# Attention with q, k and V as two scaled f16 halves in place of f32r and bf16 parts

## What was changed

q, k and V are kept as two f16 halves. So that they fit f16, powers of two are worked out on the chip: from the largest weights and biases at the start, and from the largest element of each batch's context in every pass. That maximum goes from a column in SBUF to DRAM and comes back spread over all partitions. The context is scaled in place, q through its weights, and the exponential, the bias and the output take the scales back. V has two parts in place of three, and k and q have buffers of their own for their parts.

```diff
-    VPARTS = 3
+    VPARTS = 2
...
-        k_stack_odd = sb("k_stack1", [P, H, S], F32R)
-        q_stack_odd = sb("q_stack1", [P, H, S], F32R)
+        k_stack_odd = sb("k_stack1", [P, H, S], F16)
+        q_stack_odd = sb("q_stack1", [P, H, S], F16)
...
-        parts = sb("parts", [P, C, 2, S], F32R)
+        parts_k = sb("parts_k", [P, C, 2, S], F16)
+        parts_q = sb("parts_q", [P, C, 2, S], F16)
...
-        v_sb = [sb(f"v_sb{i}", [P, T, H, VW], BF16) for i in range(2)]
+        v_sb = [sb(f"v_sb{i}", [P, T, H, VW], F16) for i in range(2)]
...
+            def save_context_maximum(b):
+                sp.wait_ge(cmax_ready, b + 1)
+                sp.dma_start(cmax_dram, cmax[:, :]).then_inc(cmax_saved, DMA_INC)
+
+            def spread_context_maximum(b):
+                sp.wait_ge(cmax_saved, DMA_INC * (b + 1))
+                sp.dma_start(cmax_all[:, :], cmax_dram.rearrange("p o -> o p").to_broadcast([P, P]))\
+                    .then_inc(cmax_in, DMA_INC)
...
                 if has(n):
-                    save(s, n, 0, 0, k_lo_ready, k_saved)
-                    save(s, n, 1, 0, k_lo_ready, k_saved)
+                    save(s, n, 0, 0, parts_k, k_lo_ready, k_saved)
+                    save(s, n, 1, 0, parts_k, k_lo_ready, k_saved)
+                if has(n + 1):
+                    save_context_maximum(s + 1)
+                    spread_context_maximum(s + 1)
...
                 nc.scalar.activation(probs_hi[u % 2][:, :, :].rearrange("p a t -> p (a t)"), st_bank[u % 2][:, :],
-                                     ACT.Exp, scale=SCALE)
+                                     ACT.Exp, bias=shift[:, 0:1], scale=exp_scale[:, n % 2:n % 2 + 1])
...
-            def values_2(b, n, j):
-                act.wait_ge(v_rest, 2 * b + j + 1)
-                nc.scalar.activation(value_part(n, j, 1), res[j][:, :].rearrange("p (h d) -> p h d", h=H),
-                                     ACT.Copy).then_inc(v2_ready, 1)
+            def context_hi(b, n, half):
+                cs = slice(half * C // 2, (half + 1) * C // 2)
+                if half == 0:
+                    act.wait_ge(scale_step, 5 * (b + 1))
+                    if n >= 2:
+                        act.wait_ge(v_psum, 2 * (b - 1))
+                nc.scalar.activation(ctx_hi[n % 2][:, cs, :], ctx_raw[:, cs, :], ACT.Copy, scale=ctx_scale[:, 0:1])
+                nc.scalar.activation(ctx_raw[:, cs, :], ctx_raw[:, cs, :], ACT.Copy, scale=ctx_scale[:, 0:1])\
+                    .then_inc(ctx_hi_ready, 1)
...
                     if k in (8, 11) and has(n + 1):
-                        cs = slice(0, C // 2) if k == 8 else slice(C // 2, C)
...
+                        context_hi(s + 1, n + 1, (k - 8) // 3)
...
+            def context_maximum(b):
+                dve.wait_ge(ctx_in, DMA_INC * (b + 1))
+                nc.vector.tensor_reduce(cmax[:, :], ctx_raw[:, :, :].rearrange("p c t -> p (c t)"), AX.X, ALU.max,
+                                        apply_absolute_value=True).then_inc(cmax_ready, 1)
+
+            def context_scale(b, n):
...
+                dve.wait_ge(cmax_in, DMA_INC * (b + 1))
+                nc.vector.tensor_reduce(ctx_top[:, :], cmax_all[:, :], AX.X, ALU.max).then_inc(scale_step, 1)
...
...
-            def values_rest(b, n, j):
+            def values_2(b, n, j):
                 dve.wait_ge(v1_ready, 2 * b + j + 1)
...
-                nc.vector.tensor_tensor(res[j][:, :].rearrange("p (h d) -> p h d", h=H),
-                                        acc[j][:, :].rearrange("p (h d) -> p h d", h=H), part,
-                                        ALU.subtract).then_inc(v_rest, 1)
-
-            def values_3(b, n, j):
-                dve.wait_ge(v2_ready, 2 * b + j + 1)
                 v = v_sb[n % 2][:, j, :, :]
-                nc.vector.tensor_tensor(v[:, :, 0:HD], res[j][:, :].rearrange("p (h d) -> p h d", h=H),
-                                        v[:, :, 2 * HD:3 * HD], ALU.subtract).then_inc(v_ready, 1)
+                nc.vector.tensor_tensor(v[:, :, 0:HD], acc[j][:, :].rearrange("p (h d) -> p h d", h=H),
+                                        v[:, :, HD:2 * HD], ALU.subtract).then_inc(v_ready, 1)
...
+                    if k == 4 and has(n + 1):
+                        context_maximum(s + 1)
+                    if k == 7 and has(n - 1):
+                        units(s - 1, n - 1)
+                    if (n, k) == (-1, 6):
+                        weight_bounds()
...
+                    if k == 7 and has(n + 1):
+                        context_scale(s + 1, n + 1)
```

More of the change, by code:

```diff
@@ L49, in attention_pass @@
     SROWS = KROWS + 2
-    SHIFT = 12 * math.log(2.0) / SCALE
+    SHIFT = 12 * math.log(2.0)
+    K_ROOM = 2.0 ** 13
+    Q_ROOM = 2.0 ** 9
+    MAX_UNIT = 2.0 ** 15
+    TINY = 1e-30
+    EXPONENT = 0x7F800000
     PAIRS = C // 2
@@ L69, in over @@
                 return {n: early.enter_context(nc.sbuf_tensor(f"{n}_raw", [P, C, D], F32)) for n in names}
-        raw = over("kqvo")
-        k_stack_odd = sb("k_stack1", [P, H, S], F32R)
-        q_stack_odd = sb("q_stack1", [P, H, S], F32R)
+        raw = over("kq")
+        k_stack_odd = sb("k_stack1", [P, H, S], F16)
+        q_stack_odd = sb("q_stack1", [P, H, S], F16)
+        raw |= {n: sb(f"{n}_raw", [P, C, D], F32) for n in "vo"}
         mix_raw = over(("mix_k", "mix_r", "mix_v"))
@@ L92, in attention_pass @@
         ctx_raw = sb("ctx_raw", [P, C, S], F32)
-        v_sb = [sb(f"v_sb{i}", [P, T, H, VW], BF16) for i in range(2)]
+        largest = sb("largest", [P, 5], F32)
+        top = sb("top", [P, 5], F32)
+        inv_top = sb("inv_top", [P, 1], F32)
+        k_bound = sb("k_bound", [P, 2], F32)
+        q_unit = sb("q_unit", [P, 1], F32)
+        q_scale = sb("q_scale", [P, 1], F32)
+        exp_unit = sb("exp_unit", [P, 1], F32)
+        v_unit = sb("v_unit", [P, 1], F32)
+        v_scale = sb("v_scale", [P, 1], F32)
+        shift = sb("shift", [P, 1], F32)
+        cmax = sb("cmax", [P, 1], F32)
+        cmax_all = sb("cmax_all", [P, P], F32)
+        ctx_top = sb("ctx_top", [P, 1], F32)
+        ctx_unit = sb("ctx_unit", [P, 2], F32)
+        ctx_scale = sb("ctx_scale", [P, 1], F32)
+        bk_scaled = sb("bk_scaled", [P, C], F32)
+        exp_scale = sb("exp_scale", [P, 2], F32)
+        o_unit = sb("o_unit", [P, 2], F32)
+        v_sb = [sb(f"v_sb{i}", [P, T, H, VW], F16) for i in range(2)]
         row_max = sb("row_max", [P, H, T], F32)
-        max_row = sb("max_row", [H * T, 2, P], F32R)
+        max_row = sb("max_row", [H * T, 2, P], F16)
         probs = sb("probs", [P, T, S], F32)
@@ L153, in attention_pass @@
         v1_ready = sem("v1_ready")
-        v_rest = sem("v_rest")
-        v2_ready = sem("v2_ready")
         v_ready = sem("v_ready")
+        largest_ready = sem("largest_ready")
+        top_psum = sem("top_psum")
+        bound_step = sem("bound_step")
+        cmax_ready = sem("cmax_ready")
+        cmax_saved = sem("cmax_saved")
+        cmax_in = sem("cmax_in")
+        scale_step = sem("scale_step")
+        units_ready = sem("units_ready")
         s_psum = sem("s_psum")
@@ L202, in chunks, with split_hi, split_lo @@
             return w.rearrange("(c p) n -> p c n", p=P)
[L204 to L209, removed]
+        def split_hi(n, raw, done, scale=1.0):
+            nc.scalar.activation(w_hi[n][:, :, :], raw[:, :, :], ACT.Copy, scale=scale).then_inc(done, 1)
+        def split_lo(n, raw, done, scale=1.0):
+            nc.vector.scalar_tensor_tensor(out=w_lo[n][:, :, :], in0=raw[:, :, :], scalar=scale,
+                                           in1=w_hi[n][:, :, :].bitcast(F32), op0=ALU.mult,
+                                           op1=ALU.subtract).then_inc(done, 1)
         def scored(n, k):
@@ L222, in _, with save @@
         def _(sp):
-            def save(b, n, pair, which, ready, saved):
+            def save(b, n, pair, which, parts, ready, saved):
                 sp.wait_ge(ready, 2 * b + pair + 1)
@@ L228, in save, with stack @@
                 dst = parts_dram[which, n % 2, :, :, :].rearrange("(c p) a t -> p c (a t)", p=P)
-                sp.dma_start(dst[:, cs, :], parts[:, cs, :, :].rearrange("p c a t -> p c (a t)").bitcast(F32)).then_inc(saved[pair], DMA_INC)
-            def stack(b, n, pair, which, dst, order, saved, stacked):
+                sp.dma_start(dst[:, cs, :], parts[:, cs, :, :].rearrange("p c a t -> p c (a t)")).then_inc(saved[pair], DMA_INC)
+            def stack(b, n, pair, which, dst, order, stacked):
                 if n == 1 and pair == 0:
-                    sp.wait_ge(w_lo_ready["qo"[which]], 1)
-                sp.wait_ge(saved[pair], DMA_INC * (b + 1))
+                    sp.wait_ge(w_lo_ready["kq"[which]], 1)
                 hs = slice(HP * pair, HP * pair + HP)
@@ L255, in stack_maxima @@
                     row = q_stack[n % 2][MROW + i:MROW + i + 1, :, :].rearrange("o h (j t) -> o (h j) t", j=T)
```

(143 more changed lines are left out.)

105 lines of the change are left out of this document (51 added, 54 removed).

## The program it belongs to

```python
# x, ctx: (64, 256, 512); 16 heads of 32; weights 512 x 512
Q = layernorm(x) @ Wq.T + bq
K = ctx @ Wk.T + bk
V = ctx @ Wv.T + bv                       # each split into 16 heads
attn = softmax(Q K^T / sqrt(32))
x = x + tanh(g_xattn) * ((attn V) @ Wo.T + bo)
h = layernorm(x); prev = h shifted by one token
xr = mu_r * h + (1 - mu_r) * prev;  xk = mu_k * h + (1 - mu_k) * prev
x = x + tanh(g_ffn) * sigmoid(xr @ W_r) * (relu(xk @ W_k)**2 @ W_v)
```

## Where the time went without the edit

| what | value |
|---|---|
| median of 3 runs (lowest to highest) | 3748.58 us (3746.77 to 3748.76) |
| the profiled execution's own time | 3748.5 us |
| its span | 3746.7 us |
| busy over the span: PE, DVE, ACT, POOL | 96%, 78%, 59%, 52% |
| from 500 to 541 us, about one pass: PE, DVE, ACT, POOL busy | 39.81, 35.63, 27.05, 26.42 us |
| from 1000 to 1400 us: 160 row maxima (16 per pass) | 680 ns each |
| there, DVE: V remainder, V third part | 680 ns, 884 ns, two of each per pass |
| there, DVE: reduction of three V parts of the output, 8 per pass | 523 ns |
| there, ACT: one exponential; context to high part; V second part | 599 ns; 623 ns; 644 ns |
| POOL residuals from 1206 to 1224 us: six of the waits ahead of them | 1.20 to 2.09 us |

### One profiled run, no edit

One profiled execution on the slowest core, in us unless ns is written; L12 is line 12 of the kernel. 1 busy time (PEld: TensorE's weight loads), 2 busy tenths in 40 slices (PEclk: granted clock), 3 DMA queues, 4 the chain that ended last, 5 costly groups with the idle time before them and its releaser, 6 DMA issues. The chain is left out here.

```text
span 3746.7 us, 83400 instructions
## 1 busy us (share of the span) xinstructions
PE 3609.9 (96%) x27722; PEld 3160.3 (84%) x27722; DVE 2935.3 (78%) x5634; ACT 2195.7 (59%) x4106; POOL 1949.9 (52%) x1622
## 2 busy tenths in 40 slices
PE   7999999999999999999999999996999999999999
PEld 6888888888888888888888888885777777777777
DVE  5888888888888888888888888877666666666664
ACT  3666666666666666666666666664344443444443
POOL 2666656666666666666666666651333323333232
PEclk9999999999999999999999999997999999999999
DMA  7676776767767677676767767651211212112121
GB/s 215 167 197 180 197 193 178 202 180 195 190 182 205 176 195 188 183 207 174 195 186 187 204 177 194 183 159 54 68 55 57 67 45 67 58 54 67 45 67 45
DMA packets 415525, 547.17 MB, mean 146 GB/s; under 512 B 30833, under 2 KB 264433, under 8 KB 415474
## 3 DMA queue, kind: packets, MB, share of 16 engines
q1 hardware_dynamic: 415474, 546.51, 53.5%
HBM read 342.96 MB, written 201.33 MB: 145 GB/s over the span
## 5 line engine op out<-in xcount | busy, mean ns | idle before, releaser
L332 POOL TENSOR_TENSOR probs_lo<-probs,probs_hi 128x512 f16<-128x512 f32 x1008 | 1184.7, 1175 | 858.2 <-ACT probs L384 858.2
L377 ACT ACTIVATE probs_hi<-bank 128x512 f16<-128x512 f32 x1024 | 611.9, 598 | 476.3 <-PE bank L711 456.5
L384 ACT ACTIVATE probs<-bank 128x512 f32<-128x512 f32 x1024 | 613.2, 599 | 221.1 <-POOL probs_lo L332 217.0
L594 DVE TENSOR_REDUCE row_max<-bank 128x2 f32<-128x512 f32 x1024 | 675.8, 680 | 22.8 <-PE bank L726 16.7
L726 PE MATMUL bank<-k_stack,q_stack 96*128 96x256 f32 x2048 | 473.1, 313 | 42.2 <-issue 19.5
L1025 POOL TENSOR_TENSOR tanh_r<-tanh_r,y_sb 128x512 f32<-128x512 f32 x128 | 201.6, 1584 | 599.4 <-DVE tanh_r L1144 595.0
L686 PE MATMUL bank<-q_stack,k_stack 98*128 98x256 f32 x2048 | 420.6, 287 | 4.5 <-DMA q_stack<-max_row 3.4
L708 PE MATMUL bank<-v_sb,probs_hi 128*128 128x97 bf16 x2048 | 379.1, 214 | 32.3 <-POOL probs_lo L332 25.6
L726 PEld LDWEIGHTS bank<-k_stack,q_stack 96*128 96x128 f32 x2048 | 322.2, 192 | 69.9 <-issue 52.6
L686 PEld LDWEIGHTS bank<-q_stack,k_stack 98*128 98x128 f32 x2048 | 341.5, 192 | 41.1 <-issue 4.0
L711 PE MATMUL bank<-v_sb,probs_hi 128*128 128x97 bf16 x2048 | 364.4, 207 | 0.0
(11 more groups left out here) (131 smaller groups left out, 10682.9 us busy)
## 6 DMA issues: line engine op xcount, KB each, us to landing
parts_dram<-parts SPq DMA_DIRECT2D x256, 512.0 KB, 6.1
k_stack<-parts_dram SPq DMA_DIRECT2D x384, 256.0 KB, 5.4
q_stack<-parts_dram SPq DMA_DIRECT2D x384, 256.0 KB, 5.0
x_sb<-in_x SPq DMA_DIRECT2D x128, 256.0 KB, 6.8
ctx_raw<-in_ctx_t SPq DMA_DIRECT2D x64, 512.0 KB, 6.3
res<-in_x SPq DMA_DIRECT2D x128, 256.0 KB, 2.7
x_dram<-res SPq DMA_DIRECT2D x128, 256.0 KB, 5.4
y_sb<-x_dram SPq DMA_DIRECT2D x128, 256.0 KB, 2.7
```

The costliest lines, as they stand in the source:

```text
L332: nc.gpsimd.tensor_tensor(probs_lo[u % 2][:, :, :], probs[:, :, :], probs_hi[u % 2][:, :, :], ALU.subtract).then_inc(probs_lo_ready, 1)
L377: nc.scalar.activation(probs_hi[u % 2][:, :, :].rearrange("p a t -> p (a t)"), st_bank[u % 2][:, :], ACT.Exp, scale=SCALE)
L384: nc.scalar.activation(probs[:, :, :].rearrange("p a t -> p (a t)"), st_bank[u % 2][:, :], ACT.Exp, scale=SCALE).then_inc(probs_ready, 1)
L594: nc.vector.tensor_reduce(row_max[:, u, :], s_bank[u % 2][:, :].rearrange("p (j t) -> p j t", j=T), AX.X, ALU.max).then_inc(max_ready, 1)
```

## Expected

TensorE and the ring of exponential and residual limit a 40 us pass by turns. Net gain 0.7 us a pass, times 64, is 45 us, less about 5 us at the start: 3708 us, range 3625 to 3785 us.

## Timing with the edit

The kernel now needs 12.9% more time.

The changed kernel takes 4231.34 us against 3747.68 us, a ratio of 1.129 (95% interval 1.127 to 1.130), 484 us more. All of it lies in the attention, which is over at about 3041 us in place of 2559 us (GpSimd's last addition of a residual input). From the first to the last issue of the context's load inside the loop (57 passes), a pass takes 46.16 us in place of 38.90; 64 times 7.26 us is 465 us.

A forecast was written before the change was run, and what follows sets the result against it.

The forecast's parts named there:

- the ring: Attention loop: second exponential and GpSimd residual limit slots TensorE doesn't; wait 0.71 us, residuals every 1.87 us or more.
- three slots, some 7 us: Attention loop: slots said to cover most of VectorE's scale's wait for two DMAs in a row; 0.2 us allowed.
- 2.7 us for each transfer: Context maximum's two DMAs in each pass: 2.7 us each when undisturbed, up to 6 us behind a save of k.
- The forecast's own sentence on the other side: Slower if the maximum's transfers come 2 us late each pass, VectorE and ScalarE standing still: about 3800 us; slower 0.30.
- An exponential was taken at 0.60 us: Second exponential of a head: 0.60 us, which with a handover makes the 0.71 us wait between residuals.
- VectorE's work: Loses 1.6 us on V and 1 us in output reduction, gets a 1.2 us maximum and seven tiny operations: about even.
- TensorE's gain: Narrower V and halved score-weight bytes: 0.25 us less in each of six slots TensorE limits, 1.5 us a pass.
- ScalarE's second pass over the context: Scaling the raw context in place: two more passes of 0.62 us; one falls into slot 11, 0.6 us back.
- The 5 us for the bounds of the weights at the start: Before the attention loop: serial bounds of the weights cost about 5 us back.

## Review

### Why the prediction was wrong

It forecast 3708 us, a gain; the kernel takes 4231 us.

**The main cause.** In every pass the context's maximum goes from a column in SBUF to DRAM and comes back over all partitions, and VectorE stands still until it is there, 5.4 us in a pass (344 us over 64 passes). ScalarE waits for VectorE's scale and GpSimd for ScalarE, so the ring stops, in which an exponential and GpSimd's residual wait for each other from head to head; TensorE stops 4.79 us for row maxima that VectorE hasn't taken, and then runs at a granted clock of 0.50 for some microseconds. With both transfers in place but nobody waiting for them, the kernel took 3879.8 us: 351.5 of the 484 us are this wait with what follows from it. How much of that is the clock isn't settled; with extra matmuls ahead of the stop TensorE kept its clock, but its longer program was then loaded again and again and the time rose to 4324.5 us.

**The step that failed.** The forecast let three slots, some 7 us, cover most of the wait for the two transfers, and allowed 0.2 us for the rest. The cover was right, the trip was mis-sized: 2.7 us for each transfer by the row of a load of 256 KB, up to 6 us behind a save of 512 KB. Measured are 7.45 us from the issue of the save to that of the spread, and 5.1 us until that lands: 12.5 us, of which some 7 are covered and 5.4 are waited for. The save moves 0.5 KB, but as 128 pieces of 4 bytes; saved as 128 pieces of 512 bytes, the same step took 1.56 us (against 7.1 in the same kernel with the small pieces) and the spread 3.5 us, 5.1 us together, which the 7 would cover. That cover is worked out: the larger pieces were run in a kernel that doesn't wait for the trip, not in the changed kernel. Why the spread lands sooner there too is open. No row of the kernel before has a save in such pieces, and its load of a column in 4-byte pieces, 2.0 us, gave no warning. The Trainium skill (DMA: Bandwidth & Descriptors, Specifications) gives 512 B as the least piece for line rate and says that the engine reads, modifies and writes below it. The 7.1 against 1.56 us agree with the side that it takes; what the engine does inside no run here shows.

The forecast's own sentence on the other side named this mechanism, but with 2 us in a pass and 3800 us. By its own sum 64 times 2 us on 3708 us are 3836 us, and its range ended at 3785 us, below either; and 5.4 us in a pass were more than both.

**Terms that were not in the sum at all.**
- SyncE waits for the save before it issues the spread, and the loads of the residual input stand behind it: with the waits for the trip gone and the exponentials short, GpSimd waited for them 18.5 us in 10 passes. Taking the two transfers out then brought 3837.3 to 3744.8 us: 92.5 us. With both in place and the save in pieces of 512 bytes the kernel took 3745.3 us, so it is the stand that cost, not the transfers.
- An exponential was taken at 0.60 us as before. With its scale and its bias read from columns it takes 778 in place of 599 ns, and the ring's period is 2.06 in place of 1.87 us. With a number for the scale and no bias, the time falls by 75 us where the trip is waited for, and by 42.5 us where it is not. The Trainium skill (ScalarE: Activation LUTs, What ACT_TABLE_LOAD costs) adds about 93 ns for each such operand. The trace agrees, 179 ns for two.

**A term that was right in size and wrong in weight.** VectorE's work was said to be about even, and it is: two operations on V's third part at 884 ns (1.8 us, not the 1.6 of the forecast) and 8 times 135 ns in the reduction of the outputs go, a maximum of 1205 ns and seven small operations of 1.5 us come. But the maximum and the scale stand between the row maxima for which TensorE waits, and at their end ScalarE waits. Leaving out the maximum and working the scale out once took 108.6 us off (3744.8 to 3636.1 us), 1.7 us in a pass. Busy time that is even over a pass is not even in the slots that it lands in.

**What was right.** TensorE's gain: eight products with V in 0.22 in place of 0.30 us, the scores behind them in 0.14 in place of 0.32 us. It was put at 1.5 us in a pass. With the whole machinery of the context's scale taken out and the exponentials short, the kernel took 3604.3 us, so the rest of the change gains 146 us, 2.3 us in a pass (VectorE's and ScalarE's saved work on V and the halved bytes of the transfers are in that; TensorE's share alone isn't measured). ScalarE's second pass over the context was put at 0.6 us in the ring; taking it out, with the scale column of the first, gave 31.8 us, 0.5 in a pass. The 5 us for the bounds of the weights at the start no run measures alone.

| kernel | us | step |
|---|---|---|
| changed | 4231.3 | |
| trip not waited for | 3879.8 | -351.5 |
| and exponentials with a number for the scale, no shift | 3837.3 | -42.5 |
| and without the transfers | 3744.8 | -92.5 |
| and without the maximum, scale worked out once | 3636.1 | -108.6 |
| and without the context's scaling | 3604.3 | -31.8 |
| before (beside the last three) | 3750.5 | +146.2 |

The steps hold in this order. In another they would differ, as the exponentials show (75 and 42.5 us).

### What to carry to other kernels

A value that a loop sends to DRAM and back costs the whole trip where its reader stands in order with the rest: price the trip from transfers with pieces of the same size in the same direction, and count who waits behind the waiting engine, the issuing queue too. A column of 4-byte elements is a bad thing to save; here the wait for 64 KB in 512-byte rows was 1.56 us, that for 0.5 KB in single elements 7.1 us. And a scale that moves from a number into a column makes each activation longer, which counts where the activation is in the ring.

### What the runs showed of the hardware that was not expected

- A DMA of 128 pieces of 4 bytes to DRAM held its waiter for 6.9 to 7.9 us in seven passes of the changed kernel, although the profile records the packets of one of them all within about 0.2 us; 128 pieces of 512 bytes landed in 1.5 us, and a load of 128 pieces of 4 bytes from DRAM in 2.0 us.
- An exponential of 128x512 took 599 ns with a number for its scale and no bias given, and 778 ns with columns for both; copies of that size took 593 and 623 ns without and 680 and 720 ns with a column for the scale.
- After a stop of 4.79 us TensorE's granted clock was 0.50 for the stretch from 1209 to 1212 us although it worked without a gap there; products of 256 columns started every 0.21 us in place of 0.12.
- With 36 more matmuls in each pass of the loop the program's loading rose from 31 to 284 packets, and TensorE stopped for 2.4 to 3.9 us at a time, some 5 us in a pair of passes.
